# Layer-0 experts: gate/up weights in two halves, and a new order of VectorE's work in a row tile

**Profiler page.** The page is one execution under the profiler, slowest core; times in us unless marked ns, Lnnn a source line. Parts: engine busy times, 40 slices in busy tenths (PEclk is TensorE's granted clock), DMA queues, the critical chain, the costliest instruction groups (busy, mean ns, idle before and its releaser), DMA issues.

```text
span 1472.4 us, 21952 instructions
## 1 busy us (share of the span) xinstructions
PE 1284.4 (87%) x6063; PEld 1042.4 (71%) x6064; DVE 668.9 (45%) x1185; ACT 560.9 (38%) x1021; POOL 821.6 (56%) x589
## 2 busy tenths in 40 slices
PE   3998289898988889584999999999899999999993
PEld 1444267777767667483998998787788878788882
DVE  4998668788887783154112212213131221312220
ACT  6655433434334344231223323434353333433441
POOL 6995556677675665125333633745657465464562
PEclk9999599999999999655999999999999999999996
DMA  7553434555646663663212421534435243352332
GB/s 237 161 183 117 155 78 113 159 137 150 173 110 186 178 194 90 192 226 102 88 57 86 123 93 68 141 121 131 118 131 148 105 133 111 111 154 95 108 100 36
DMA packets 67898, 191.28 MB, mean 130 GB/s; under 512 B 10928, under 2 KB 19120, under 8 KB 57520
## 3 DMA queue, kind: packets, MB, share of 16 engines
q1 hardware_dynamic: 47600, 143.86, 28.3%
q0 software_dynamic: 17920, 42.28, 15.1%
q10 hardware_dynamic: 2304, 4.20, 0.7%
HBM read 253.34 MB, written 47.06 MB: 204 GB/s over the span
## 4 chain that ended last, share of the span: by engine, by line
PE 56%; POOL 12%; issue 11%; DMA 10%; DVE 6%; ACT 3%; DVEq 1%; POOLq 1%; ACTq 0%; SPq 0%
PE bank L1183 21%; PE bank L1253 21%; PE bank L1104 8%; DMA out<-yo,idx 4%; PE bank L991 4%; DMA rgu<-gu 3%; DMA out<-yb,idx 2%; POOL A_ek L538 2%; POOL A_e L544 2%; PE bank L1003 1%; POOL A_ekv L541 1%; POOL wcl L689 1%; POOL A_t L554 1%; POOL wdn L638 1%; PE bank L1106 1%
## 5 line engine op out<-in xcount | busy, mean ns | idle before, releaser
L689 POOL TENSOR_TENSOR wcl<-wrw,wch 128x1024 fp32r<-128x1024 f32 x128 | 320.2, 2512 | 303.0 <-ACT wch L924 302.9
L1699 DVE SCALAR_TENSOR_TENSOR htl<-bank,hth 128x512 fp32r<-128x512 f32 (+1 forms) x256 | 130.8, 553 | 511.9 <-ACT hth L948 511.9
L948 ACT ACTIVATE hth<-bank 128x512 fp32r<-128x512 f32 (+1 forms) x256 | 111.8, 489 | 440.3 <-PE bank L1183 435.1
L1183 PE MATMUL bank<-XTh,wch 128*128 128x512 f32 (+2 forms) x640 | 226.7, 354 | 16.7 <-POOL wcl L689 8.5
L1183 PE MATMUL bank<-XTh,wcl 128*128 128x512 f32 (+2 forms) x640 | 223.2, 349 | 0.0
L1183 PE MATMUL bank<-XTl,wch 128*128 128x512 f32 (+2 forms) x640 | 222.8, 348 | 0.0
L1253 PE MATMUL bank<-wch,hth 128*128 128x512 f32 x500 | 197.7, 395 | 7.3 <-DVE bank L1723 4.4
L1253 PE MATMUL bank<-wch,htl 128*128 128x512 f32 x500 | 196.6, 393 | 0.0
L1253 PE MATMUL bank<-wcl,hth 128*128 128x512 f32 x500 | 196.2, 392 | 0.0
L1104 PE MATMUL bank<-wgu,xth 128*128 x592 | 171.0, 411 | 17.0 <-issue 10.0
L1183 PEld LDWEIGHTS bank<-XTh,wch 128*128 128x128 f32 x640 | 121.6, 190 | 36.1 <-issue 21.9
(11 more groups left out here) (235 smaller groups left out, 2083.0 us busy)
## 6 DMA issues: line engine op xcount, KB each, us to landing
rgu<-gu SPq DMA_DIRECT2D x42, 2048.0 KB
wrw<-wc SPq DMA_DIRECT2D x64, 1024.0 KB, 4.8
rdn<-dn SPq DMA_DIRECT2D x41, 1024.0 KB
A_kT<-fs_t SPq DMA_DIRECT2D x16, 256.0 KB, 3.3
sgT<-x_t SPq DMA_DIRECT2D x4, 1024.0 KB, 7.2
ek_d<-A_ek SPq DMA_DIRECT2D x16, 256.0 KB, 2.6
eu_d<-A_e SPq DMA_DIRECT2D x16, 256.0 KB, 2.8
hbuf<-h_rows SPq DMA_DIRECT2D x4, 1024.0 KB, 9.5
```

Of the source, the lines that this page charges most:

```text
L689: g.tensor_tensor(half_of(wcl, p), half_of(wrw, p), half_of(wch, p).bitcast(F32), ALU.subtract)\
L948: s.activation(hth[p][:, c:c + n], banks[h][:, 0:n], ACT.Relu).then_inc(f_hh, 1)
L1183: last = m.matmul(bank_[:, 0:n], w1c(w, wp)[:, k, sub * P:(sub + 1) * P], a[:, xp, k, c:c + n], start=(k == 0 and i == 0), stop=(k == KD - ...
L1699: v.scalar_tensor_tensor(htl[p][:, c:c + n], banks[h][:, 0:n], 0.0, hth[p][:, c:c + n].bitcast(F32), ALU.max, ALU.subtract).then_inc(f_hl, 1)
```

**Starting point.**

| what | before |
|---|---|
| time, median of 3 runs (lowest, highest) | 1469.52 us (1467.31, 1471.83) |
| profiled execution: its time, its span | 1474.13 us, 1472.4 us |
| TensorE matmul busy | 1284.4 us, 87% of the span |
| TensorE weight load busy | 1042.4 us, 71% |
| VectorE busy | 668.9 us, 45% |
| ScalarE busy | 560.9 us, 38% |
| GpSimd busy | 821.6 us, 56% |
| mean granted TensorE clock | 0.931 |

**Reference program.**

```python
# layer 0, experts (N = 2048 rows, D = 512, 8 experts, top 2, hidden size 512)
hh = jnp.einsum('nd,edf->nef', xf, gate_up)          # gate_up: (8, 512, 1024)
gate, up = jnp.split(hh, 2, axis=-1)
act = jax.nn.gelu(gate, approximate=False) * up
y = jnp.einsum('nef,efd->ned', act, down)            # down: (8, 512, 512)
out = jnp.einsum('ne,ned->nd', combine * per_expert_scale, y)

# layer 1, scan: forward and backward scans of ekv (num) and ek (den), then
num = nf + nb - ekv + euk * vf
den = df + db - ek + euk
base = jax.nn.sigmoid(r) * (num / jnp.maximum(den, 1e-08))
```

**Patch.**

- The gate/up load of a tile becomes two DMAs, one for each half of the contraction blocks (`KD = 4`, so blocks 0-1 and 2-3), each with its own semaphore.
- ScalarE rounds the halves in two instructions, each behind its own wait; the first keeps its place after GELU, the second comes after the copy of the turned activations, ahead of the down weights. Each half signals by itself.
- VectorE's low rest of a half waits for that half alone, and each half signals by itself.
- TensorE's gate/up product waits for the first half, does the first 12 of its 24 matmuls, then waits for the second.
- On VectorE the low part of the turned activations now comes right after the numerator scans, the first half of the next weights right after it, and the ratio, the denominator scans and the numerator's sum come behind; the ratio moves from the odd tile of a pair to the even one.

```diff
@@ SyncE: loads
-            sp.dma_start(rgu[0][:, :, :].rearrange("p k f -> p (k f)"), gu[0]).then_inc(d_rgu[0], 16)
+            half_cols = (slice(0, HK * 2 * F0), slice(HK * 2 * F0, KD * 2 * F0))
+            for h in range(2):
+                sp.dma_start(rgu[0][:, HALVES[h], :].rearrange("p k f -> p (k f)"), gu[0][:, half_cols[h]])\
+                  .then_inc(d_rgu[0][h], 16)
...
-                static_wait(sp, d_lgu, t - 1)
-                sp.dma_start(rgu[p][:, :, :].rearrange("p k f -> p (k f)"),
-                             gu[bass.ds(e, 1)].rearrange("o p f -> (o p) f"), cond=c,
-                             bounds_check="skip_entire_dma").then_inc(d_rgu[p], 16)
+                static_wait(sp, d_lgu, 2 * t - 2)
+                for h in range(2):
+                    sp.dma_start(rgu[p][:, HALVES[h], :].rearrange("p k f -> p (k f)"),
+                                 gu[bass.ds(e, 1)].rearrange("o p f -> (o p) f")[:, half_cols[h]], cond=c,
+                                 bounds_check="skip_entire_dma").then_inc(d_rgu[p][h], 16)
@@ ScalarE
-            def hi_gu(t, p, n_in):
+            def hi_gu(t, p, n_in, h):
                 c = act.value_load(chgi[0:1, bass.ds(t, 1)], min_val=0, max_val=1)
-                act.wait_ge(d_rgu[p], 16 * n_in)
-
-                static_wait(act, d_gu, t - 1)
-
-                static_wait(act, d_hgu, t)
-
-                s.activation(tick[0:1, 1:2], tick[0:1, 0:1], ACT.Copy)
+                if h == 0:
+                    static_wait(act, d_gu, t - 1)
+                act.wait_ge(d_rgu[p][h], 16 * n_in)
+                static_wait(act, d_hgu, 2 * t + h)
+
+                s.activation(tick[0:1, 1 + 9 * h:2 + 9 * h], tick[0:1, 0:1], ACT.Copy)
                 with act.If(c):
                     n = act.value_load(wplace[0:1, bass.ds(t, 1)], min_val=0, max_val=2)
-                    s.activation(place_of(wgu, n), rgu[p][:, :, :], ACT.Copy)
-                s.activation(tick[0:1, 2:3], tick[0:1, 0:1], ACT.Copy).then_inc(d_hgu, 1)
+                    s.activation(place_of(wgu, n)[:, HALVES[h], :], rgu[p][:, HALVES[h], :], ACT.Copy)
+                s.activation(tick[0:1, 2 + 9 * h:3 + 9 * h], tick[0:1, 0:1], ACT.Copy).then_inc(d_hgu, 1)
...
-                    hi_gu(t + 2, p, i + 2)
+                    hi_gu(t + 2, p, i + 2, 0)
                     if not (first and p == 0):
                         store_y(t - 1, 1 - p)
...
                         act.dma_start(ratio_d[i - 3], rtb[:, :, :]).then_inc(c_out, 16)
+                    hi_gu(t + 2, p, i + 2, 1)
                     hi_dn(t + 1, 1 - p, i + 1 + p)
@@ TensorE
                 pe.wait_ge(d_xl, t + 1)
-                pe.wait_ge(d_lgu, t + 1)
-                if_rows(some, products(p, xth, xtl, place_of(wgu, n), place_of(wgu, n + 1), (GP, UP), F0), 2, d_gu)
+                pe.wait_ge(d_lgu, 2 * t + 1)
+                terms = list(products(p, xth, xtl, place_of(wgu, n), place_of(wgu, n + 1), (GP, UP), F0))
+                half = len(terms) // 2
+                with pe.If(some):
+                    for o, a, w, start, stop in terms[:half]:
+                        m.matmul(o, a, w, start=start, stop=stop, skip_group_check=True)
+                    pe.wait_ge(d_lgu, 2 * t + 2)
+                    for o, a, w, start, stop in terms[half:-2]:
+                        m.matmul(o, a, w, start=start, stop=stop, skip_group_check=True)
+                pe.wait_ge(d_lgu, 2 * t + 2)
+                for o, a, w, start, stop in terms[-2:]:
+                    last = m.matmul(o, a, w, start=start, stop=stop, skip_group_check=True)
+                last.then_inc(d_gu, 1)
@@ VectorE
             def lo_gu(t, p, half):
 
                 c = dve.value_load(chgi[0:1, bass.ds(t, 1)], min_val=0, max_val=1)
-                ks = slice(half * KD // 2, (half + 1) * KD // 2)
-                if half == 0:
-                    dve.wait_ge(d_hgu, t + 1)
-
-                static_wait(dve, d_lgu, t)
+                ks = HALVES[half]
+                dve.wait_ge(d_hgu, 2 * t + half + 1)
+
+                static_wait(dve, d_lgu, 2 * t + half)
...
-                if half == 1:
-                    v.tensor_copy(tick[0:1, 9:10], tick[0:1, 0:1]).then_inc(d_lgu, 1)
+                v.tensor_copy(tick[0:1, 9 + 4 * half:10 + 4 * half], tick[0:1, 0:1]).then_inc(d_lgu, 1)
...
                     if p == 1 and cond:
                         scans_num(i - 1)
-                        scans_den(i - 1)
-                    if p == 1 and fin:
-                        ratio1(i - 2)
                     dve.wait_ge(d_ah, t + 1)
                     v.tensor_tensor(atl[p][:, :, :], quad(TA), ath[p][:, :, :].bitcast(F32), ALU.subtract)\
                      .then_inc(d_al, 1)
+                    lo_gu(t + 2, p, 0)
+                    if p == 0 and fin:
+                        ratio1(i - 2)
                     if p == 1 and cond:
+                        scans_den(i - 1)
                         num(i - 1)
-                    lo_gu(t + 2, p, 0)
                     if p == 0 and cond:
                         terms(i - 1)
```

More of the change, by code:

```diff
@@ L179, in adaln_moe_kernel @@
         wdn = at(64, "wdn", [P, 4, KD, D], F32R)
+        HK = KD // 2
+        HALVES = (slice(0, HK), slice(HK, KD))
         def place_of(w, n):
@@ L292, in adaln_moe_kernel @@
         d_xr = [sem(f"D_rows_in{i}") for i in range(XRD)]
-        d_rgu = [sem(f"D_gate_up_in{i}") for i in range(2)]
+        d_rgu = [[sem(f"D_gate_up_in{i}_half{h}") for h in range(2)] for i in range(2)]
         d_rdn = [sem(f"D_down_in{i}") for i in range(2)]
@@ L448, in _ @@
             for p in range(2):
-                sp.wait_ge(d_rgu[p], 16 * (NG // 2 + 1))
+                for h in range(2):
+                    sp.wait_ge(d_rgu[p][h], 16 * (NG // 2 + 1))
                 sp.wait_ge(d_rdn[p], 16 * (NG // 2 + 1 - p))
@@ L860, in hi_x @@
                 s.activation(xth[p][:, :, :], quad(TX), ACT.Copy).then_inc(d_xh, 1)
-            act.wait_ge(d_rgu[0], 16)
-            s.activation(wgu[:, 2, :, :], rgu[0][:, :, :], ACT.Copy).then_inc(d_hgu, 1)
+            for h in range(2):
+                act.wait_ge(d_rgu[0][h], 16)
+                s.activation(wgu[:, 2, HALVES[h], :], rgu[0][:, HALVES[h], :], ACT.Copy).then_inc(d_hgu, 1)
             act.wait_ge(d_rdn[0], 16)
@@ L869, in _ @@
             act.wait_ge(s_hs[0], 16 * B)
-            hi_gu(1, 1, 1)
+            for h in range(2):
+                hi_gu(1, 1, 1, h)
             def store_y(t, p):
@@ L1617, in ratio1 @@
                                        ALU.mult, ALU.mult).then_inc(c_rat, 1)
[L1619 to L1622, removed]
+            for h, ks in enumerate(HALVES):
+                dve.wait_ge(d_hgu, h + 1)
+                v.tensor_tensor(wgu[:, 3, ks, :], rgu[0][:, ks, :], wgu[:, 2, ks, :].bitcast(F32), ALU.subtract)\
+                 .then_inc(d_lgu, 1)
             lo_x(0, 0)
```

**Outcome.** Run time stayed within half a per cent, up by 0.33%.

The changed kernel takes 1476.55 us (median of 20 runs, 1469.87 to 1481.19) against 1470.03 us for the kernel before in the same comparison (20 runs): ratio 1.0033, 95% interval 1.0019 to 1.0046. It is slower by about 5 us by the ratio (6.5 us between the medians) where 20 us less were forecast.

A forecast was written before the change was run, and what follows sets the result against it. TensorE, with the most work in layer 0's expert stage, was held by VectorE at seven expert changes. Gains of 18 us in waits and 7 us in clock, less about 1 and 4 us, net 20: 1449.5 us, range 1434 to 1464.

The forecast's parts named there:

- the gain at the change: TensorE's waits for VectorE around seven expert changes, 25.3 us: about 18 us to go, plus 7 us of clock loss.
- clock loss: TensorE's lower clock after idling at an expert change: about 1.5 us regained at each of five changes, 7 us.
- the step that sized GpSimd: GpSimd's down-projection rounding, leading the chain at 478 us, keeps part of the later gains, some 4 us.
- the later denominator scans: Scans behind VectorE's half-weight work; GpSimd waits for them before it rounds, scatters and gathers; counted only towards a slower time.
- its slower case: Late scans and ScalarE's second half-wait cost 1 us in each of 16 row-tile pairs, no gain: 1485 us; slower 0.11.
- the small instructions: Small instructions and waits on the critical engines, about 1 us, set against the gain.

**Why the prediction was wrong.**

**The main cause.** The change joins a gain and a larger loss. The weights in halves gain: with VectorE's order put back the kernel takes 1463.7 us, against 1471.02 us for the kernel before beside it, ratio 0.9953. VectorE's new order loses: on top of the halves the kernel takes 1476.55 us, and the order by itself takes 1488.94 us, ratio 1.0121. The loss is read where an expert changes. The halves shorten the tile of the change, but GpSimd then works, in program order, through 5 us of down-projection rest ahead of the scatter and the gather that ScalarE and TensorE need next, and the new order makes it wait longer for a scan ahead of that (30.0 us in all, 10.2 before); the gain is given back two tiles later. That this rest is what the change runs into is shown by another pair of runs: with three quarters of it left out, the change is worth 10.1 us (1467.12 us without it, 1457.03 us with it); with the full rest the ratio is 1.0033.

**Right: the gain at the change.** The prediction counted 25.3 us of TensorE waits for VectorE around seven changes of expert, said 18 us of it would go, and added 7 us of clock loss (1.5 us at each of five changes is 7.5): 25 us in all. The two waits fell by 15.8 us. At the first three changes the tile, from one GELU to the next, fell from 14.4, 14.1 and 14.2 us to 10.9 us each, 3.3 us a change, or about 23 us if all seven had given as much (an estimate). The wait for the gate/up rest vanished, and the 22 matmuls that had taken 6.97 us took 5.38 us, 1.6 us less; two tiles later 12 matmuls took 4.40 us where 3.05 us are usual, so most of that clock was lost again.

**Wrong: the step that sized GpSimd.** The prediction said that GpSimd's work on the down weights (their low rest, which it called rounding) "keeps part of the later gains, some 4 us". As the change stands, it kept everything. The tiles two behind the first three changes went from 10.8, 11.2 and 11.0 us to 15.0, 16.0 and 15.1 us, 13.0 us lost where 10.0 had been won. Leaving out three quarters of the rest was worth 4.5 us in the kernel before and 19.5 us in the changed one, so the rest costs the change about 15 us (an estimate from these two) and not 4. Even with VectorE's order put back, the two tiles of a change gained 1.0 to 2.2 us together, and not 3.3. The mechanism at the change near 272 us: GpSimd's rest runs from 292.37 us for 5.1 us in the kernel after, 293.88 us for 5.0 us before, so it hardly came forward. Its scatter was issued at 298.23 us, and ScalarE's next copy stood idle 3.00 us, until it had landed at 303.28 us, with the activations behind it (with three quarters of the rest left out that copy waits 1.72 us, for TensorE); the gather issued at 300.42 us kept TensorE waiting 2.56 us for its rows. In the kernel before, the scatter was issued at 299.39 us, but that copy came at 306.56 us and had waited for TensorE: TensorE was late enough there not to meet GpSimd. A chain of waits shows who is last; it had shown VectorE at the early changes and GpSimd only at the late ones, and the prediction took GpSimd for a limit only where it led the chain. The Trainium skill, in "PSUM — Partial Sum Buffer", section "Engine vs sequencer instructions", says that the queues of ScalarE, VectorE and GpSimd are strict first in, first out; the trace agrees, with the copy of 0.60 us that waited 3.00 us and the next copy directly behind it.

**Wrong: the order was left out of the sum.** The prediction named the later denominator scans only in its slower case, at 1 us for each of 16 pairs, 16 us; in its sum they stood at nothing. That mechanism is real: with the new order and without the halves the kernel lost about 18 us (1488.94 against 1471.02 us), with the halves about 12 us (ratio 1.0033 against 0.9953), and GpSimd's wait for the backward denominator scan went from 10.2 to 42.8 us (30.0 us in the changed kernel). It should have stood in the likeliest case, since at the first three changes GpSimd's rest comes right behind these sums. In the kernel before, the rest began 0.3 to 0.6 us after the GELU of the changed tile; in the changed kernel it began 2.9 us after it.

**Which piece of the order.** Putting back the scans alone gave 1471.2 us (1.0014), the ratio alone 1475.8 us (1.0040), both together 1466.2 us (0.9952). So the loss belongs to the pair. With the scans alone back, the wait for the scan was down to 12.6 us, but the ratio still lay in the even tile, which took 10.6 us against 10.0 us with the old order where no expert changes; and at two changes VectorE's bound on the denominators, usually 0.43 us, fell into GpSimd's rest and lasted 5.20 us. That stall by itself is not the reason: at the third change it lasted 1.46 us and the tile two behind was the longest (15.76 us), and with both pieces back it lasted 3.75 to 5.20 us. That the two pieces need each other is measured; how they do, step by step, is only argued.

**Not the cause: the small instructions.** With VectorE's order put back, the halves keep all of them, and that kernel is 7 us faster than the one before. TensorE's unexplained wait before the gate/up products rose from 10.1 to 22.6 us, but it goes with the place of the ratio: it is 19.1 to 22.6 us in the four kernels with halves that have the ratio in the even tile, and 13.9 to 14.9 us in the three that have it in the odd tile. In one tile without a change, near 328 us, it was 1.15 us, and 0.51 us in the same tile with the halves and the old order; that is the step from 10.0 to 10.6 us. So it is a cost of the order, still there (21.0 us) in the fastest kernel of all, the one with three quarters of GpSimd's rest left out; what TensorE waits for there stays open. Moving GpSimd's rest ahead of the denominator sums did not help (1473.16 us): VectorE then waited 20.3 us for the denominators.

**What to carry to other kernels.**

Before shortening one engine's wait, look at what the other engines do two or three steps later, and ask how much earlier they can be there too: a gain is kept only if the next in-order engine has that much slack. Periods of one instruction that runs once in every tile show in a few lines where a gain is won and where it is given back. When a diff joins a split with a reordering, price them apart; here one was a gain of 0.5% and the other a loss, of 1.2% by itself and 0.8% on top of the first.

**What the runs showed of the hardware.**

A VectorE instruction with one input (128 x 512, 0.43 us in the median) lasted up to 5.20 us when it began while GpSimd was in its four back-to-back subtractions of 1.28 us each (5.01 us): from 293.64 to 298.84 us beside a rest from 293.54 to 298.55 us with the scans alone put back, and 3.92 us from 295.28 us in the kernel before. In the kernel after it came just ahead of them, at 292.14 us, and kept its 0.43 us; the reciprocal that then ran beside them took its usual 3.35 us. The Trainium skill, in "SBUF — State Buffer", section "SBUF: two separate sides", says that VectorE, in some kinds of instruction, and GpSimd share one pair of ports, that the first to start holds it for the whole instruction, and that the other is blocked. The trace agrees that VectorE is blocked while GpSimd holds the ports. It shows besides that the wait need not end with one GpSimd instruction of 1.28 us: VectorE stood through four in a row (5.20 us) at two changes. It can end there, though: at the third change of the same run the same instruction began at 422.56 us, 0.10 us behind the rest, and lasted 1.46 us, and the second subtraction took 1.47 us. What decides between the two stays open.
